# A ViT block's tail: last norm taken on unnormalised rows, the order of the tail's tiles changed, two constant matmuls added

**Profile.** How to read it: one execution, slowest core, us unless ns; L and a number is a source line. 1 busy time by engine, 2 the same in 40 slices (tenths; PEclk the granted TensorE clock), 3 DMA queues, 4 the chain that set the end, 5 groups by cost and what they waited for, 6 DMA issues and landing times.

```text
span 102.1 us, 2781 instructions
## 1 busy us (share of the span) xinstructions
PE 83.5 (82%) x1093; PEld 71.7 (70%) x1093; DVE 72.4 (71%) x191; ACT 47.6 (47%) x109; POOL 58.1 (57%) x84
## 2 busy tenths in 40 slices
PE   4997999797799696999989169999999999953400
PEld 2376899695687366679868059999999999842300
DVE  5849768677398969987797667389536767968520
ACT  0095930042634164696791031995646942442300
POOL 7603247603599999999992920597630940750320
PEclk9999999999999999999999985999999999999555
DMA  2999968949991212110000000000000000012011
GB/s 40 387 347 316 274 108 260 149 161 391 324 321 53 45 41 57 40 32 6 0 0 0 3 0 6 0 0 0 0 6 0 0 3 0 0 29 74 0 48 55
DMA packets 9932, 9.13 MB, mean 89 GB/s; under 512 B 3648, under 2 KB 8896, under 8 KB 9920
## 3 DMA queue, kind: packets, MB, share of 16 engines
q1 hardware_dynamic: 8384, 7.52, 26.1%
q10 hardware_dynamic: 1536, 1.44, 4.7%
HBM read 7.91 MB, written 0.52 MB: 83 GB/s over the span
## 4 chain that ended last, share of the span: by engine, by line
PE 38%; POOL 29%; DVE 13%; issue 7%; ACT 5%; ACTq 4%; POOLq 1%; DVEq 0%
PE bank L344 32%; POOL w_lo L1307 5%; POOL ternary_space L1341 5%; PE bank L336 5%; POOL w_lo L1348 4%; POOL hb_space L1398 3%; POOL xhat L1383 3%; POOL xhat L1384 3%; ACTq L745 2%; ACT early_r L753 2%; DVE early L1142 2%; POOL rstd L1312 1%; ACTq L743 1%; DVE stats L974 1%; DVE early_r L932 1%
## 5 line engine op out<-in xcount | busy, mean ns | idle before, releaser
L344 PE MATMUL bank<-early_r 128*128 128x256 f32 x88 | 12.8, 295 | 1.0 <-DVE early_r L932 0.5
L344 PE MATMUL bank<-late_r,w_hi 128*128 128x256 f32 x64 | 12.4, 306 | 0.9 <-ACT late_r L856 0.9
L344 PEld LDWEIGHTS bank<-early_r 128*128 128x128 f32 x88 | 11.4, 197 | 1.5 <-DVE early_r L932 0.8
L865 ACT ACTIVATE ff_space<-bank,b1c 128x256 f32<-128x256 f32 x16 | 8.1, 504 | 7.6 <-PE bank L344 7.6
L1317 POOL TENSOR_TENSOR rstd<-var,neg_half 128x1 f32<-128x1 f32 x7 | 3.9, 553 | 12.7 <-DVE var L1177 12.7
L344 PEld LDWEIGHTS bank<-late_r,w_hi 128*128 128x128 f32 x64 | 10.3, 214 | 1.1 <-issue 1.1
L336 PE MATMUL bank<-cst,early 128*128 128x128 f32 x44 | 7.6, 293 | 3.5 <-DVE early L1142 2.1
L336 PEld LDWEIGHTS bank<-cst,early 128*128 128x128 f32 x44 | 5.3, 149 | 5.7 <-DVE early L1142 2.5
L776 ACT ACTIVATE early<-turned_rows 128x64 f32<-128x64 f32 x16 | 4.1, 255 | 10.7 <-DVE turned_rows L970 10.5
L1312 POOL TENSOR_TENSOR rstd<-var,neg_half 128x2 f32<-128x2 f32 (+1 forms) x5 | 3.9, 787 | 8.0 <-DVE var L984 4.6
L446 PEld LDWEIGHTS bank<-AT,early 128*32 128x32 f32 x240 | 4.3, 109 | 6.0 <-ACT early L776 4.2
(11 more groups left out here) (143 smaller groups left out, 232.4 us busy)
## 6 DMA issues: line engine op xcount, KB each, us to landing
ff_space<-in_L_attn_W_dram SPq DMA_DIRECT2D x2, 1024.0 KB, 10.6
early<-in_x_dram SPq DMA_DIRECT2D x3, 512.0 KB, 6.9
early<-in_L_tok_W_dram ACTq DMA_DIRECT2D x3, 256.0 KB, 3.3
x<-in_L_tok_pos_emb_dram ACTq DMA_DIRECT2D x4, 128.0 KB, 9.0
out_dram<-early SPq DMA_DIRECT2D x4, 128.0 KB
cst<-in_consts_dram SPq DMA_DIRECT2D x1, 456.0 KB, 4.8
a_in<-in_L_attn_A_dram SPq DMA_DIRECT2D x1, 256.0 KB, 9.7
proj_in<-in_L_attn_Wb_dram SPq DMA_DIRECT2D x1, 256.0 KB, 10.5
```

What stands on the lines that cost most here:

```text
L344: ins = nc.tensor.matmul(dst, lhs[i][a], rhs[i][b], start=first and n == 0, stop=last and n == len(passes) - 1, skip_group_check=check)
L865: ins = nc.scalar.activation(dst, bank[j % 4][:, (j // 4) * D:(j // 4 + 1) * D], ACT.Gelu, bias=b1c[:, j:j + 1])
```

**Starting point.**

- median of 3 runs: 105.16 us (104.34 to 105.76)
- profiled execution: 105.07 us, span 102.1 us
- busy PE / DVE / ACT / POOL: 82% / 71% / 47% / 57% of the span
- TensorE busy, 72 to 89.2 us: 17.2 of 17.2 us, granted clock 1.00
- TensorE busy, 89.2 to 94.7 us: 2.29 of 5.5 us
- last row sum `last_sum(3)` starts: 96.00 us
- last norm ends: 98.43 us

**Task.**

```python
h = patches(x) @ W.T + b + pos_emb                   # 512 rows of 256 (32 images x 16 tokens)
h = layernorm(h + attn_block(h))                     # attention, recurrence, FFN (256 -> 1024 -> 256)
def L0_ffn(x):                                       # x: the rows of h
    xh = x @ H                                       # Hadamard, 256 x 256
    scale = clip(max(abs(xh), axis=-1), 1e-05) / 7
    xq = clip(round(xh / scale), -8, 7) * scale
    return xq @ ternary(weight).T
out = layernorm(h + L0_ffn(h))
def layernorm(x): return (x - mean(x)) / sqrt(var(x) + 1e-05)
```

**Change tried.** The first norm of the tail is no longer applied to the rows ahead of the last sum: the last sum takes the raw rows and the quantisation step, and the last variance gets `(var + 1e-5) * 1e-5` added in place of `1e-5`. So `tail_norm` on ScalarE, `qscale` on VectorE and the first norm's factor and shift on GpSimd go; GpSimd now makes the floor of the step with a power of 0.5 and a multiplication. On TensorE the transposes, rotations and ternary products of tiles 0 and 1 stand earlier among `up` and `down`, and two matmuls on a constant tile (256 and 512 columns, float32) are put among the last transposes and products. The lists of VectorE, ScalarE and GpSimd are reordered to go with it; on VectorE `quantise(0)` now stands ahead of `tail_sum(1)`, and `tail_moments(3)` behind `tail_lo(3)`.

```diff
@@ -693,38 +694,42 @@
             norm2_transposes(1)
             down(0, range(2, FJ))
 
+            def hold_clock_tail(cols):
+                nc.tensor.matmul(bank[0][:, 0:cols], warm[:, 0:P], warm[:, 0:cols], start=True, stop=True)
+
             for part in (rhs_hi_part, rhs_lo_part):
                 for j in (0, 1):
                     up(1, j, part)
             tail_transposes(0)
             down(1, range(0, 4))
             up(1, 2)
+            rotate(0)
             down(1, range(4, FJ))
             up(1, 3)
-            rotate(0)
+            tail_transposes(1)
             up(1, 4)
-            tail_transposes(1)
+            quant_transposes(0)
             up(1, 5)
+            rotate(1)
             up(1, 6)
+            ternary(0)
             up(1, 7)
-            quant_transposes(0)
             down(2, range(0, 2))
-            rotate(1)
+            quant_transposes(1)
             down(2, range(2, 4))
-            ternary(0)
-            down(2, range(4, 6))
-            down(2, range(6, FJ))
-            quant_transposes(1)
-            down(3, range(0, 2))
+            ternary(1)
+            down(2, range(4, FJ))
+            down(3, range(0, 3))
             tail_transposes(2)
-            ternary(1)
-            down(3, range(2, 4))
+            down(3, range(3, 5))
             rotate(2)
-            down(3, range(4, FJ))
+            down(3, range(5, FJ))
             tail_transposes(3)
+            hold_clock_tail(D)
             quant_transposes(2)
             rotate(3)
             ternary(2)
+            hold_clock_tail(2 * D)
             quant_transposes(3)
             ternary(3)
 
@@ -870,11 +875,6 @@
                 act.wait_ge(h2_T, t + 1)
                 nc.scalar.copy(h2T_hi[:, t].rearrange("p k n -> p (k n)"), down_bank[t][:, 0:D]).then_inc(h2T_hi_s, 1)
 
-            def tail_norm(t):
-                act.wait_ge(shift3, t + 1)
-                nc.scalar.activation(h2[:, t], tail_rows[:, t], ACT.Identity, scale=rstd[:, t:t + 1],
-                                     bias=shift_tail[:, t:t + 1]).then_inc(h2_ready, 1)
-
             def last_norm(t):
 
                 act.wait_ge(rstd4, t + 1)
@@ -895,22 +895,18 @@
             tail_hi(0)
             gelu(1, 2)
             gelu(1, 3)
+            tail_hi(1)
             gelu(1, 4)
-            tail_hi(1)
+            quant_copy(0)
             gelu(1, 5)
             gelu(1, 6)
             gelu(1, 7)
-            quant_copy(0)
-            tail_norm(0)
-            tail_norm(1)
             quant_copy(1)
+            last_norm(0)
             tail_hi(2)
-            tail_norm(2)
-            last_norm(0)
+            last_norm(1)
             tail_hi(3)
             quant_copy(2)
-            last_norm(1)
-            tail_norm(3)
             quant_copy(3)
             last_norm(2)
 
@@ -1172,12 +1168,12 @@
                 after(n_stats)
                 return step(nc.vector.bn_aggr(mv[:, t], stats[:, t]))
 
-            def add_eps(t, n_aggr, done):
+            def tail_variance(t, n_aggr):
                 after(n_aggr)
-                nc.vector.tensor_scalar(var[:, t:t + 1], mv[:, t, 1:2], EPS, None, ALU.add).then_inc(done, 1)
+                nc.vector.tensor_scalar(var_tail[:, t:t + 1], mv[:, t, 1:2], EPS, None, ALU.add).then_inc(var3, 1)
 
             def tail_moments(t):
-                add_eps(t, aggregate(t, tail_stats(t)), var3)
+                tail_variance(t, aggregate(t, tail_stats(t)))
 
             def tail_lo(t):
                 dve.wait_ge(h2T_hi_s, t + 1)
@@ -1192,7 +1188,7 @@
 
             def quantum(t, n_size):
 
-                dve.wait_ge(rstd3, t + 1)
+                dve.wait_ge(floor3_s, t + 1)
                 after(n_size)
                 return step(nc.vector.tensor_scalar(qstep[:, t:t + 1], amax[:, t:t + 1], 1.0 / QMAX, floor3[:, t:t + 1],
                                                     ALU.mult, ALU.max))
@@ -1201,8 +1197,6 @@
                 after(n_quantum)
                 return step(nc.vector.reciprocal(qinv[:, t:t + 1], qstep[:, t:t + 1]))
 
-            n_qscale = []
-
             def scale_rows(t, n_inverse):
 
                 after(n_inverse)
@@ -1213,25 +1207,31 @@
 
                 after(n_scaled)
                 nc.vector.tensor_scalar(quant[:, t], quant[:, t], QMIN, ROUND, ALU.max, ALU.add).then_inc(quant_ready, 1)
-                n_qscale.append(step(nc.vector.tensor_tensor(qscale[:, t:t + 1], qstep[:, t:t + 1], rstd[:, t:t + 1],
-                                                             ALU.mult)))
 
             def quantise(t, n_size):
-                round_rows(t, scale_rows(t, invert(t, quantum(t, n_size))))
-
-            def last_sum(t):
+                n_quantum = quantum(t, n_size)
+                round_rows(t, scale_rows(t, invert(t, n_quantum)))
+                return n_quantum
+
+            def last_sum(t, n_quantum):
+
                 dve.wait_ge(fin_done, t + 1)
-                dve.wait_ge(h2_ready, t + 1)
-                after(n_qscale[t])
-                return step(nc.vector.scalar_tensor_tensor(f_rows[:, t], down_bank[t][:, 0:D], qscale[:, t:t + 1],
-                                                           h2[:, t], ALU.mult, ALU.add))
+                dve.wait_ge(tail_rows_ready, t + 1)
+                after(n_quantum)
+                return step(nc.vector.scalar_tensor_tensor(f_rows[:, t], down_bank[t][:, 0:D], qstep[:, t:t + 1],
+                                                           tail_rows[:, t], ALU.mult, ALU.add))
 
             def last_stats(t, n_sum):
                 after(n_sum)
                 return step(nc.vector.bn_stats(stats[:, t], f_rows[:, t]))
 
             def last_moments(t, n_sum):
-                add_eps(t, aggregate(t, last_stats(t, n_sum)), var4)
+
+                n_aggr = aggregate(t, last_stats(t, n_sum))
+                dve.wait_ge(var3, t + 1)
+                after(n_aggr)
+                nc.vector.scalar_tensor_tensor(var[:, t:t + 1], var_tail[:, t:t + 1], EPS, mv[:, t, 1:2],
+                                               ALU.mult, ALU.add).then_inc(var4, 1)
 
             def last_norm(t):
                 dve.wait_ge(rstd4, t + 1)
@@ -1253,39 +1253,27 @@
             split_gelu(1, 0)
             tail_lo(0)
             split_gelu(1, 2)
+            n_quant0 = quantise(0, row_size(0))
             tail_sum(1)
-            n = row_size(0)
             tail_moments(1)
-            quantise(0, n)
+            tail_lo(1)
             split_gelu(1, 4)
-            tail_lo(1)
+            n_quant1 = quantise(1, row_size(1))
             split_gelu(1, 6)
-            quantise(1, row_size(1))
+            last_moments(0, last_sum(0, n_quant0))
+            last_moments(1, last_sum(1, n_quant1))
             tail_sum(2)
-
-            n2 = tail_stats(2)
-            n0 = last_sum(0)
-            n2 = aggregate(2, n2)
-            n0 = last_stats(0, n0)
-            add_eps(2, n2, var3)
+            tail_moments(2)
             tail_lo(2)
-            add_eps(0, aggregate(0, n0), var4)
-            n1 = last_sum(1)
-
-            n2 = row_size(2)
-            n1 = last_stats(1, n1)
-            n2 = quantum(2, n2)
-            n1 = aggregate(1, n1)
-            n2 = invert(2, n2)
-            add_eps(1, n1, var4)
-            n2 = scale_rows(2, n2)
+            n_quant2 = quantum(2, row_size(2))
+            n = invert(2, n_quant2)
             tail_sum(3)
-            round_rows(2, n2)
+            round_rows(2, scale_rows(2, n))
+            tail_lo(3)
             tail_moments(3)
-            tail_lo(3)
-            quantise(3, row_size(3))
-            last_moments(2, last_sum(2))
-            last_moments(3, last_sum(3))
+            n_quant3 = quantise(3, row_size(3))
+            last_moments(2, last_sum(2, n_quant2))
+            last_moments(3, last_sum(3, n_quant3))
             last_norm(3)
 
         @block.gpsimd
@@ -1321,12 +1309,12 @@
                 nc.gpsimd.tensor_scalar(shift_tail[:, t:t + 1], mv[:, t, 0:1], rstd[:, t:t + 1], -1.0,
                                         ALU.mult, ALU.mult).then_inc(done, 1)
 
-            def block_norm(t):
-
-                tail_scale(t, var3)
-                nc.gpsimd.tensor_scalar(floor3[:, t:t + 1], var[:, t:t + 1], rstd[:, t:t + 1], 1e-5 / QMAX,
-                                        ALU.mult, ALU.mult).then_inc(rstd3, 1)
-                tail_shift(t, shift3)
+            def quantum_floor(t):
+
+                pool.wait_ge(var3, t + 1)
+                after(step(nc.gpsimd.tensor_tensor(floor3[:, t:t + 1], var_tail[:, t:t + 1], root[:, 0:1], ALU.pow)))
+                nc.gpsimd.tensor_scalar(floor3[:, t:t + 1], floor3[:, t:t + 1], 1e-5 / QMAX, None,
+                                        ALU.mult).then_inc(floor3_s, 1)
 
             def result_norm(t):
 
@@ -1359,6 +1347,7 @@
                 nc.gpsimd.tensor_tensor(hidden(p, 1, j), g[:, j], hidden(p, 0, j).bitcast(F32),
```

(18 more changed lines are left out.)

**Outcome.** Slower: a run takes 1.6% more time than it did.

The changed kernel takes 106.28 us (median of 4 runs, 105.94 to 107.5) against 105.03 us for the kernel before in the same comparison: ratio 1.0155, 95% interval 1.0092 to 1.0219. It is slower; the interval leaves open whether by more or less than 2%. The profiled execution took 106.26 us, span 104.5 us, against 105.07 and 102.1 us.

A forecast was written before the change was run, and what follows sets the result against it. TensorE was taken to bound the kernel to about 89.2 us, then tile 3's chain through all engines. Terms +1.1 +0.2 +0.5 -0.6 gave about +1.2 us (1.8 with the clock's risk): 106.3 us, 8 in 10 between 105.0 and 107.4.

The forecast's parts named there:

- Removing the norm on the rows, the step's product and the shift gives nothing: ScalarE's norm, VectorE's step product and GpSimd's shift lie neither on TensorE's path nor on tile 3's chain: no gain.
- Tile 1's sum stalls TensorE by 1.1 us: VectorE rounds tile 0 first, so the sum is ready about 78.6 us; TensorE reaches tile 1's transposes at 77.47: +1.1 us.
- Nothing behind the stall has slack: Behind tile 1's transposes TensorE has no slack, so the wait of about 1.1 us is not absorbed.
- The way to the other side: VectorE's tile 1 sum comes in time for TensorE and the clock holds through the last norm: about 104.6 us.
- Tile 2's rotation, with less work ahead of it, costs 0.2 us: On TensorE, the rotation of tile 2 has less work ahead of it: 0.2 us added.
- The late floor of tile 3 costs 0.5 us: Tile 3's statistics follow its low part, so the floor comes at 92.9 us, the maximum at 92.42: about +0.5 us.
- The clock comes back with the constant matmuls, up to 0.6 us: Constant products may keep TensorE's clock for the last four products, 1.22 us at half clock: up to 0.6 us back, more likely than not.

**Why the prediction was right, and where its terms were off.**

**The main cause is the order of the tail's tiles, above all on VectorE.** The change put the rounding of tile 0 ahead of tile 1's row sum on VectorE, and TensorE, which had gone through this place without a gap, stood idle for 0.85 us ahead of tile 1's transposes. Moving that one sum back, ahead of the scaling of tile 0, brought the end of the last norm 0.81 us earlier. The changed kernel took 106.28 us against 105.03 (ratio 1.0155, interval 1.0092 to 1.0219).

Times below are counted from the start of tile 0's transposes, up to which TensorE's order is the same in all kernels; the last norm ended 25.96 us after it before the change and 27.18 us after it with the change. Point by point, with what was forecast for each:

- *Removing the norm on the rows, the step's product and the shift gives nothing.* Right. With the new arithmetic in the old order and no constant matmuls the kernel took 1.0013 times the time before (0.9939 to 1.0087), and the last `down` matmul came at 16.49 us against 16.46. ScalarE's and GpSimd's norms were off the path. The last variance costs 0.08 us more, which the forecast did not count.
- *Tile 1's sum stalls TensorE by 1.1 us.* Right in its place and cause, but 0.25 us too large: it was 0.85 us. From maximum to the end of rounding of tile 0 VectorE takes 1.78 us (76.79 to 78.57 us of the span), as the forecast had read off tile 3; but each pass starts some 0.08 us before the last one ends, at the maximum and again at the sum, and TensorE came 0.1 us later than set down. The Trainium skill says of VectorE, ScalarE and GpSimd (PSUM — Partial Sum Buffer, Engine vs sequencer instructions) that their queues are "strict FIFO". The trace agrees: tile 1's sum started at 78.49 us of the span, behind the rounding, and with its place in the list changed it started right behind the reciprocal.
- *Nothing behind the stall has slack.* Right: of the 0.85 us at the transposes, 0.81 us came off the end when the sum was moved.
- *The way to the other side: the sum comes in time, because tile 0's maximum starts right after the earlier rotation.* That didn't happen: TensorE was through with the rotation at 76.11 us of the span, but VectorE, whose list has the split of a chunk first, waited for ScalarE until 76.44 us and took the maximum at 76.79.
- *Tile 2's rotation, with less work ahead of it, costs 0.2 us.* Too small: the gap is 0.47 us (TensorE free at 88.86 us of the span, rotation at 89.33) where it was 0.11 us before, so 0.36 us. Two `down` chunks stand between transposes and rotation, without the ternary product that stood there before, and ScalarE's copy and VectorE's low part take from 88.35 to 89.17 us. This term was read from the trace alone; a rotation one chunk later wasn't tried.
- *The late floor of tile 3 costs 0.5 us.* Right in kind, too large: the quantisation step starts 0.43 us after the row maximum in place of 0.11, so 0.32 us. The forecast counted the whole distance from the maximum to the floor as loss, but the step followed the maximum by 0.11 us before as well. With a constant in place of the floor in the changed kernel the tail behind the last `down` matmul was 0.46 us shorter.
- *The clock comes back with the constant matmuls, up to 0.6 us.* The size came near, 0.48 us in the two profiles (the four matmuls took 0.73 us at the full clock, not half of 1.22); the cause is not shown. The last product (tile 3's) ran at a granted clock of 0.50 (1.2 GHz) in the kernel before and of 1.00 (2.4 GHz) in the changed one, but without the constant matmuls the changed kernel was seen once at 0.50 and once at 1.00, and the old order with the new arithmetic was seen at 1.00 without them as well. The clock held in 4 profiles of 4 with them and in 2 of 4 without, so they may help; so few profiles don't settle it, and the 0.48 us may in part or in whole be the run's luck: the clock fell 0.1 us ahead of the last product in the kernel before and 0.4 us behind it in the changed one.

So the sum of +1.1 +0.2 +0.5 -0.6 = +1.2 us came out as +0.85 +0.36 +0.32 -0.48, and terms that the forecast did not have of +0.17 us (+0.08 for the last variance, the rest in small pieces): +1.22 us in the profiles. That the total was so close is partly luck: the stall and the floor were forecast 0.43 us too long together, and a rotation forecast too short, a clock gain forecast too large and the terms left out made up for it. Where both orders had the full clock at the last product, the last norm ended at 27.18 and 27.20 us in the new order and at 25.49 and 25.64 us in the old one: without the clock, the order costs about 1.5 to 1.7 us.

**What to carry to other kernels.**

Work moved up on an engine that takes its list in order pushes back what stood there: before moving a tile's work up, see what the bottleneck engine will wait for next, and leave that ahead of the long chain, if need be in the middle of it, as the sum between reciprocal and scaling. Removing work from engines off the path gives nothing until one of them ends a wait. Where whole times scatter by 4%, count from a mark that the change can't move, and take more than one profile before a clock that held is put down to an edit.

**What was not expected of the hardware.**

TensorE's clock at the end depended on the run: the same program, the changed kernel without its constant matmuls, with the same 1.73 us of idle time ahead of tile 3's last transposes, ran the last product once at 0.50 (1.22 us for four matmuls) and once at 1.00 (0.74 us). And back-to-back passes of VectorE with no dependence between them overlap in this trace: a 0.43 us pass at 76.44 us was followed by one that started at 76.79 us.
